# Layer 3: rotated keys by moving half heads between partitions; layer 2: q's split moved to GpSimd

**Trace summary.** The page is one execution under the profiler, slowest core; times in us unless marked ns, Lnnn a source line. Parts: engine busy times, 40 slices in busy tenths (PEclk is TensorE's granted clock), DMA queues, the critical chain, the costliest instruction groups (busy, mean ns, idle before and its releaser), DMA issues. The chain is left out here.

```text
span 5397.3 us, 85858 instructions
## 1 busy us (share of the span) xinstructions
PE 4114.4 (76%) x24924; PEld 2849.2 (53%) x24925; DVE 3037.0 (56%) x8759; ACT 2048.4 (38%) x4694; POOL 1224.2 (23%) x1617
## 2 busy tenths in 40 slices
PE   5777388835963999999879467779889999967606
PEld 3554255523742766666568445545556666643205
DVE  5665577732443676667633377762155556564585
ACT  3777143311211555555412124341134444432371
POOL 3443111122023123332324222321000000010151
PEclk8999688867986999999989778899999999988858
DMA  5442422131126010000039644420000000010001
GB/s 121 87 95 60 110 46 52 44 113 67 64 67 222 25 37 23 12 7 6 2 91 240 176 86 85 82 58 17 25 5 6 4 6 4 4 49 0 0 0 62
DMA packets 216380, 304.98 MB, mean 57 GB/s; under 512 B 37911, under 2 KB 173423, under 8 KB 207922
## 3 DMA queue, kind: packets, MB, share of 16 engines
q1 hardware_dynamic: 178098, 256.49, 18.3%
q0 software_dynamic: 27648, 36.18, 2.9%
q10 hardware_dynamic: 10368, 9.44, 0.5%
HBM read 190.74 MB, written 138.94 MB: 61 GB/s over the span
## 5 line engine op out<-in xcount | busy, mean ns | idle before, releaser
L1016 POOL DMA_INDIRECT x_slots<-L1fh,L1fslot_of x256 | 252.5, 986 | 78.3 <-issue 78.3
L1293 DVE TENSOR_REDUCE L3nmax<-L3score 128x1 f32<-128x512 f32 x256 | 174.2, 681 | 164.0 <-PE L3score L442 164.0
L379 ACT COPY L3pT<-L3ptp 128x512 f32<-128x512 f32 x256 | 150.0, 586 | 287.0 <-PE L3ptp L458 286.9
L1879 PE MATMUL L3fb<-L3fdownT,x 128*128 128x256 f32 x384 | 87.4, 388 | 218.0 <-DVE x L1847 217.6
L1301 ACT ACTIVATE L1prob<-L1score,L1nmax 128x256 f32<-128x256 f32 x512 | 238.7, 476 | 31.8 <-DVE L1nmax L554 18.6
L554 DVE TENSOR_REDUCE L1nmax<-L1score 128x2 f32<-128x512 f32 x256 | 174.8, 683 | 111.4 <-PE L1score L445 90.4
L2513 DVE CUSTOM_DVE_ANT_0 L0masked<-L0score,L0maskrows 128x256 f32<-128x256 f32 x512 | 192.1, 420 | 78.2 <-issue 75.3
L379 ACT COPY L1pT<-L1ptp 128x512 f32<-128x512 f32 x256 | 150.1, 586 | 204.8 <-PE L1ptp L458 195.8
L562 PE MATMUL L1work<-L1stream,L1wkv 128*128 128x256 f32 x512 | 127.3, 393 | 129.3 <-DMA L1stream<-in_ctxT 126.8
L2518 DVE TENSOR_REDUCE L2nmax<-L2score 128x2 f32<-128x512 f32 x256 | 171.8, 686 | 94.8 <-PE L2score L2706 93.9
L2628 ACT ACTIVATE L0fprobT<-L0ftscore 128x512 f32<-128x512 f32 x256 | 147.6, 603 | 170.4 <-PE L0ftscore L2723 168.8
(11 more groups left out here) (524 smaller groups left out, 11166.0 us busy)
## 6 DMA issues: line engine op xcount, KB each, us to landing
L1fwgu<-in_L1fwgu SPq DMA_DIRECT2D x64, 384.0 KB, 4.1
L0ks<-k_parts SPq DMA_DIRECT2D x96, 128.0 KB
L1fwd<-in_L1fwd SPq DMA_DIRECT2D x64, 192.0 KB, 4.3
L2ks<-k_parts SPq DMA_DIRECT2D x96, 128.0 KB
x_slots<-L1empty SPq DMA_DIRECT2D x8, 1344.0 KB, 14.8
L1fxs<-x_slots SPq DMA_DIRECT2D x64, 168.0 KB, 4.5
m_slots<-L0fnothing SPq DMA_DIRECT2D x9, 1024.0 KB, 11.2
moe0rows<-m_slots SPq DMA_DIRECT2D x72, 128.0 KB, 2.0
```

The source lines that it names most:

```text
L379: nc.scalar.copy(pT[p][:, :, :].rearrange("p a b -> p (a b)"), ptp[:, :]).then_inc(S["pT_copied"], 1)
L1016: nc.gpsimd.indirect_dma_start(dram["x_slots"], bass.IndirectOffsetOnAxis(slot_of[par][:, t, k:k + 1], 0), rows[par][:, t, :], None, bound ...
L1293: return nc.vector.tensor_reduce(nmax[:, p, 0:1], bank[:, :], AX.X, ALU.max, negate=True)
L1879: mm = nc.tensor.matmul(yp[q % 2][:, 0:D], oq[q % 2][:, k * P:(k + 1) * P], wT["down"][:, k, :], start=(k == 0), stop=(k == FT - 1))
```

**Old kernel.**

| what | us |
|---|---|
| median of three runs | 5386.8 |
| profiled execution, time / span | 5399.06 / 5397.3 |
| TensorE, VectorE, ScalarE, GpSimd busy | 4114.4, 3037.0, 2048.4, 1224.2 |
| layer 3 attention, 3965 to 4800 (835 us): TensorE, VectorE, ScalarE busy; granted clock | 798.92, 489.27, 393.48; 1.00 |
| layer 2 attention, 3135 to 3605 (470 us): TensorE, VectorE, GpSimd busy; granted clock | 355.81, 354.08, 134.03; 0.87 |
| layer 2 in that stretch: TensorE's scores idle until q_parts has landed | 52.1 in 14 waits |

**Computes.**

```python
# layer 3 attention: 8 heads of 64; keys are 256 context rows and 256 latent rows
def rope_rotate_k(k):                      # context keys only
    half = 32
    neg_half = concatenate([-k[..., half:], k[..., :half]], axis=-1)
    return k * cos + neg_half * sin
# layer 2 attention: 16 heads of 16; q and k are rotated likewise. The kernel
# splits q and k each into three bfloat16 parts for its score products.
```

**Modification.** Layer 3: the second projection ("kr") and its weights `wkr` go. ScalarE copies the projected keys from PSUM to `plain` in SBUF, SyncE starts four transfers of 32 partitions each that write them to `turned` with the half heads exchanged, and VectorE multiplies, multiplies and adds from SBUF in slots 6 and 8; scores wait for the new semaphore `k_ready`. Two of the remaining jobs change places (k 2 from slot 6 to 5, v 0 from 8 to 7). Layer 2: `split_slots` is empty, so GpSimd splits q directly behind k, ahead of `split_tops(0, ...)`.

```diff
+                            if rotation:
+                                for half in range(2):
+                                    rotation["move"](sp, half, 2 * i + par)
...
+                    if rotation:
+                        for i in range(2):
+                            rotation["rotate"](dve, i, c, par)
...
+                        if rotation and not last and h in rotation["slots"]:
+                            rotation["rotate"](dve, rotation["slots"][h], c + 1, 1 - par)
...
+                    if rotation and h % 8 == 0:
+                        pe.wait_ge(S["k_ready"], 2 * c + h // 8 + 1)
...
-        plan = [("c", 0, 2), ("k", 0, 4), ("kr", 0, 5), ("k", 2, 6), ("kr", 2, 7), ("v", 0, 8), ("h", 0, 8.5),
+        plan = [("c", 0, 2), ("k", 0, 4), ("k", 2, 5), ("v", 0, 7), ("h", 0, 8.5),
                 ("v", 4, 9), ("q", 0, 10), ("kl", 0, 11), ("q", 2, 12), ("kl", 2, 13), ("vl", 0, 14), ("vl", 4, 15)]
...
-            if kind == "kr":
-                return project(nc, work, wkr, cT, (m, m + 1))
...
-            to, table = (mixed, cos) if kind == "k" else (turned, sin)
-            ins = nc.vector.tensor_tensor(to[:, :, :], work[:, :].rearrange("p (a b) -> p a b", a=2),
-                                          table[:, :].unsqueeze(1).to_broadcast([P, 2, SEQ]), ALU.mult)
-            if kind == "k":
-                return ins
-            ins.then_inc(S["rope"], 1)
-            eng.wait_ge(S["rope"], (MT // 2) * c + m // 2 + 1)
-            return nc.vector.tensor_tensor(kT[par][:, m:m + 2, 0:SEQ], mixed[:, :, :], turned[:, :, :], ALU.add)
+            wait(eng, S["k_ready"], 2 * (c - 1) + m // 2 + 1)
+            return nc.scalar.copy(flat(plain[m // 2][:, :, :]), work[:, :])
+
+        def move_halves(sp, i, c):
+            sp.wait_ge(S["pro_copied"], NP * c + kinds_at["k", 2 * i] + 1)
+            for at in range(0, P, 32):
+                sp.dma_start(turned[i][at ^ 32:(at ^ 32) + 32, :, :], plain[i][at:at + 32, :, :]
+                             ).then_inc(S["stacked"][i], 16)
+
+        def rotate(dve, i, c, par):
+            dve.wait_ge(S["pro_copied"], NP * c + kinds_at["k", 2 * i] + 1)
+            dve.wait_ge(S["stacked"][i], 64 * (c + 1))
+            nc.vector.tensor_tensor(turned[i][:, :, :], turned[i][:, :, :],
+                                    sin[:, :].unsqueeze(1).to_broadcast([P, 2, SEQ]), ALU.mult)
+            nc.vector.tensor_tensor(plain[i][:, :, :], plain[i][:, :, :],
+                                    cos[:, :].unsqueeze(1).to_broadcast([P, 2, SEQ]), ALU.mult).then_inc(S["rope"], 1)
+            wait(dve, S["scores"], 16 * (c - 1))
+            dve.wait_ge(S["rope"], 2 * c + i + 1)
+            nc.vector.tensor_tensor(kT[par][:, 2 * i:2 * i + 2, 0:SEQ], plain[i][:, :, :], turned[i][:, :, :], ALU.add
+                                    ).then_inc(S["k_ready"], 1)
...
+                    rotation=dict(slots={6: 0, 8: 1}, move=move_halves, rotate=rotate) if latents else None,
...
-                                              split_slots=[6, 7, 8, 9], pro_at=spread([0, 2, 4, 8]),
+                                              split_slots=[], pro_at=spread([0, 2, 4, 8]),
```

More of the change, by code:

```diff
@@ L94, in attention_stage @@
         qT_of, kT_of, v_of = fns["q"], fns["k"], fns["v"]
+        rotation = fns.get("rotation")
         route = fns.get("route")
@@ L166, in _ @@
                                 sp.dma_start(dst, src).then_inc(S["stream"][par], 16)
+                    if rotation:
+                        for c in range(BATCH - 2, BATCH):
+                            for half in range(2):
+                                rotation["move"](sp, half, c)
                 wait(sp, S["zeroed"], 16 * len(fns["fills"]))
@@ L1188, in make @@
         if latents:
-            wkr = sb("wkr", [P, KT, INNER])
             gammax, betax = sb("gammax", [P, KT]), sb("betax", [P, KT])
             cos, sin = sb("cos", [P, SEQ]), sb("sin", [P, SEQ])
-            turned, mixed = sb("turned", [P, 2, SEQ]), sb("mixed", [P, 2, SEQ])
+            plain = [sb(f"plain{i}", [P, 2, SEQ]) for i in range(2)]
+            turned = [sb(f"turned{i}", [P, 2, SEQ]) for i in range(2)]
             ch, cT = sb("ch", [P, QT, D]), sb("cT", [P, KT, SEQ])
-            weights += [(wkr[:, :, :], dram[L + "wkr"].rearrange("(k p) m -> p k m", p=P)),
-                        (gammax[:, :], dram[L + "gammax"]), (betax[:, :], dram[L + "betax"]),
+            weights += [(gammax[:, :], dram[L + "gammax"]), (betax[:, :], dram[L + "betax"]),
                         (cos[:, :], dram["cos64"]), (sin[:, :], dram["sin64"])]
@@ L1305, in pro_engine @@
         def pro_engine(j):
-            return "dve" if kinds[j][0] in ("h", "c", "kr") or (latents and kinds[j][0] == "k") else "act"
+            return "dve" if kinds[j][0] in ("h", "c") else "act"
         def score_needs(u):
@@ L1312, in score_needs @@
             return kinds_at["q", u // 4 * 2] + 1 if u % 4 == 0 else None
-        frees = {"q": "scores", "k": "scores", "kr": "scores", "kl": "scores", "v": "pv", "vl": "pv"}
+        frees = {"q": "scores", "k": None if latents else "scores", "kl": "scores", "v": "pv", "vl": "pv"}
         return dict(weights=weights, norm=norm, bias=bias, gate=2, empty=empty, fills=fills,
@@ L3328, in lay_out @@
     a["ctx"] = f["ctx_1024"].reshape(BATCH, QT, P, D).transpose(0, 2, 1, 3)
-    turn64 = (np.arange(512) // 64) * 64 + (np.arange(512) + 32) % 64
-    a["L3wkr"] = f["L3_xattn_Wkv"][:, turn64]
     a["L3gamma"], a["L3beta"] = col(f["L3_xattn_gamma_l"]), col(f["L3_xattn_beta_l"])
```

**Predicted.** The prediction took TensorE to bound layer 3 and the load of q's parts to close layer 2's cycle. Layer 3's 49 us less minus layer 2's 8 us more gave 41 us less: 5346 us, range 5326 to 5369.

**Effect.** The edit saved 1.8% of the run time.

| what | before | after |
|---|---|---|
| median (four runs each), us | 5389.68 | 5295.51 (5292.1 to 5300.1) |
| ratio to before, 95% interval | | 0.982, 0.9804 to 0.9836 |
| profiled span | 5397.3 | 5295.3 |
| layer 3: from the first score product to the last | 847.0 | 771.0 |
| layer 3: one batch in the steady state | 55.0 | 50.0 |

The kernel is 94 us faster; 5346 us was forecast, with 5326 as the lowest likely. By the profiled spans, which differ by 102 us, four fifths of it lie in layer 3 (76 us in its pipeline, 7 ahead of it) and 15 us in layer 2's pipeline; the stages that neither part touches differ by up to 2 us.

A forecast was written before the change was run, and what follows sets the result against it.

The forecast's parts named there:

- TensorE bounds that stage: Layer 3's attention: TensorE is the limit, busy for 798.92 of 835 us at the full granted clock.
- The price of a removed projection: Layer 3: each projection job costs 1.58 us of TensorE's sequence; thirty jobs behind the first batch give 47 us.
- The sum of layer 3: Layer 3: removed jobs and weights gain, VectorE's held-up work costs 6 us; together 49 us less.
- VectorE's bursts: Layer 3, slots 6 and 8: three VectorE operations in a row can delay a maximum or division; 0.4 us a batch, 6 us.
- The transfers and the extra copies: Layer 3: transfers have two or more heads' time to land, copies go to a ScalarE under half busy; no cost.
- The first batch and the weights: Layer 3's start: the first batch's two jobs save 3 us each, the weights that need no loading 2 us.
- Layer 2, 8 us more: Layer 2 in all: q's split on GpSimd, with later tops and slower first batches, costs 8 us.
- the landing of q's parts closes the cycle: Layer 2: the load of q's parts closes the cycle; TensorE's scores sit idle 52.1 us for it.
- The delay of the tops: Layer 2, GpSimd: the tops' split moves from 3363.14 to near 3367, q's load behind it; some 0.3 us a batch, 5 us.
- The first two batches: Layer 2's start: the first two batches, in series, add 4 us.

**Why the prediction was right in direction and less than half in size.**

The main cause of the outcome is layer 3: 76 us of the 102 us between the profiled spans are 5.0 us in each batch of its pipeline, where 2.8 had been forecast (the forecast was 41 us less in all, the timed result 94). Of the 5.0 us some 2.2 are the two projections that went and 2.8 are the place of one job, v's projection, which moved one slot forward. TensorE bounds that stage, as the prediction said: 739 of 760 us busy after (3940 to 4700), at granted clock 1.00.

**The price of a removed projection, 1.58 us each.** Nearly right: a slot with one takes 3.34 us and an empty one 1.61, so 1.73. The forecast price was taken from two heads without a job, 3.55 us, and the second of them holds a wait of 0.23 us on VectorE: they take 1.61 and 1.94 us. A stretch that closes on a wait is not a clean price. This term is 5 us short over 30 jobs.

**What else a job holds: the step that failed.** The sum of layer 3 counted a removed job at its matmul time alone, and put the move of v at nothing. All jobs pass through one PSUM bank, and each waits until the one before has been copied out. Before, the turning of h (a transposition on TensorE) waited 0.92 us for ScalarE's copy of v in the same slot, and slot 8 took 5.10 us; with v one slot earlier slot 8 takes 2.05. Of the 3.05, 1.73 is v's own work moved into a slot that a removed job left, and 1.32 is idle time that vanished (0.92 in that wait, the rest in shorter gaps around the two jobs); slot 6, empty after, lost 0.19 of gaps besides its 1.73. So 2 x 1.73 + 1.32 + 0.19 = 4.97 us, the measured 5.0. Both halves were tested: with the two projections' matmuls alone left out of the old kernel, a batch falls by 2.3 us only (813.0 us for the stage's pipeline instead of 847.0), since VectorE's hold on the bank turns into a new wait of 0.76 us; and with only v put back to slot 8 in the new kernel a batch rises by 2.8 us (812.8 instead of 771.0). The wait of h on ScalarE's copy stood in the trace of before.

**VectorE's bursts, 0.4 us a batch.** They cost next to nothing as shipped: the three operations take 2.1 us and lie under v's projection, and no slot is more than 0.04 us longer than before. The mechanism is real: with v moved away from slot 7, TensorE waits 1.63 us behind them in each batch. The rotation's place is free because the job's place covers it.

**The transfers and the extra copies, off the path.** Right: no wait of the profile names the transfers; ScalarE's copy replaces VectorE's as what empties the bank, and TensorE's wait behind it in the epilogue's slot is 0.75 us where it was 0.79.

**The first batch and the weights, 8 us.** Right: from the stage's first weights to the first scores 57.4 us became 50.5.

**Layer 2, 8 us more.** Wrong in sign: 13 us less by the timed ratios, with an uncertainty of some 12, and 15 us less by the span of its pipeline. The step that failed was that the landing of q's parts closes the cycle, so that only the later tops count and the 2.7 us that VectorE is spared do not. The delay of the tops came as said (5.0 us behind the start of q's split instead of 1.4), and it cost little: the load was issued 9.5 us behind that start on average instead of 9.4. But the split starts sooner on GpSimd, 0.77 us behind the start of the addition that finishes the rotated q, where VectorE took 1.21. And the cycle goes on behind the landing: a round, from one rotated q to the next, has a first part up to k's projection, with q's split, its load and the wait for it, and a second part from there to the next rotated q. The averages of 11 rounds, from the timelines:

| kernel, us | round | first part | second part |
|---|---|---|---|
| before | 31.95 | 17.9 | 14.1 |
| after the change | 30.7 | 17.2 | 13.5 |
| before, q's split cut to 8 of 512 columns | 31.3 | 17.15 | 14.2 |
| before, TensorE kept busy in the wait | 31.3 | 18.7 | 12.65 |

Two further kernels with the old layer 2 had rounds of 32.1 and 32.6 us with second parts of 14.3 and 14.6, so some tenths are chance. The change shortened both parts by 0.6 us. With q's split cut short on VectorE and nothing of it on GpSimd the kernel took 0.9968 of its time, 17 us less, by these averages all of it in the first part; there VectorE is relieved, but q's own split is shorter too, and the two were not told apart. With GpSimd splitting q and as many operations put back on VectorE it took 26 us more than the shipped change: two-input operations of VectorE stretched from 0.67 to 1.37 and 1.78 us beside GpSimd's, so that run counts the load and this contention together. A shorter and earlier split of q goes with the first part's gain in both kernels; how much of that gain is VectorE's relief stays open. The first two batches, forecast at 4 us more, took 1.3 us more.

The second part's gain has to do with an effect that was not in the prediction at all, the clock. The waits of 2.5 to 5.0 us for q's parts let TensorE's granted clock fall to 0.5, and k's projection behind them took 571 ns a matmul record on average against 379 at full clock; after the change the waits are mostly near 2 us and the average is 421 ns. By the Trainium skill, "TensorE: Matmul & The Clock Gate", section "HAM oscillation — how this bites in real kernels", a wait for a transfer can throttle TensorE again in every round of a loop; the trace of before agrees, in 11 of 13 rounds between 3160 and 3570 (two projections behind waits of 3.37 and 2.93 us ran at full clock). Idle matmuls in the wait kept the clock at 1.00 in the second part, which then took 12.65 us instead of 14.1; their own 4.5 us took most of that back, and 6 us were left (0.9988, interval 0.9978 to 0.9998). After the change six of the 11 second parts took 12.6 to 12.7 us, where two had before; in four of the other five the granted clock was 1.00 too, and VectorE was busy throughout. That GpSimd's later tops split the long wait into two short ones is read from the traces and was not tested by itself.

**What to carry to other kernels.**

Where jobs share a bank, price a removed one as its work plus the waits of its neighbours, read slot by slot; and look where the remaining jobs move, since one job's place was worth as much here as the matmuls of two. A cycle that waits for a transfer's landing has a part behind the landing too: follow it round by round from one end to the other, and look at the granted clock behind the wait. Give work to GpSimd while VectorE has few operations with two SBUF inputs, and count both the move's cost and the relief.

**What the runs showed of the hardware.**

Additions of VectorE (128x512, float32, both inputs in SBUF) took 1.37 and 1.78 us while GpSimd ran its own additions and 0.67 us behind them; GpSimd's subtraction of the same size went from 1.15 to 1.48 us. Each of the two long ones ended 0.55 us behind the end of the GpSimd operation that it had met (3366.17 and 3366.72 us; 3369.07 and 3369.62 us). The Trainium skill, "SBUF — State Buffer", section "Who interferes with whom", says that an instruction of VectorE with two inputs in SBUF contends with one of GpSimd that reads SBUF. It calls the ports that the two share an exclusive lock. These lengths agree. VectorE's maxima from PSUM kept 0.68 us beside the same operations.

k's projection in layer 2 ran slow (3.1 to 3.65 us for its eight records) in 11 of 13 rounds before, behind waits of 2.5 to 5.0 us, and in 2 of 13 after, where the waits were 4.0 and 1.8 us. Ten idle matmuls put into the wait took 4.5 us, and the projection behind them 1.89 us in every round.
